# A fused decoder layer: mask tiles turned ahead and kept in DRAM, a wider first pair in the last block, split casts shared with ScalarE

**Trace summary.** One profiled execution on the slowest core, in us unless ns is written; L12 is line 12 of the kernel. 1 busy time (PEld: TensorE's weight loads), 2 busy tenths in 40 slices (PEclk: granted clock), 3 DMA queues, 4 the chain that ended last, 5 costly groups with the idle time before them and its releaser, 6 DMA issues. The chain is left out here.

```text
span 2139.2 us, 28328 instructions
## 1 busy us (share of the span) xinstructions
PE 1747.2 (82%) x9640; PEld 831.2 (39%) x9640; DVE 1415.2 (66%) x2922; ACT 1149.4 (54%) x1580; POOL 793.8 (37%) x529
## 2 busy tenths in 40 slices
PE   5989878888888888888886679999999984499990
PEld 4556532222322332233221344333333323388880
DVE  6233288998899889988986867888888814011112
ACT  1222124888788878887885325656656660122220
POOL 3065142676567656665660531111010002300006
PEclk9999967999999999999999779999999995699995
DMA  5966143353322332242210232110100020155534
GB/s 160 105 229 240 55 130 105 99 172 105 91 73 79 111 90 71 78 110 78 77 31 8 89 105 62 35 35 18 36 18 10 1 85 25 46 196 205 190 129 118
DMA packets 138241, 197.94 MB, mean 93 GB/s; under 512 B 15265, under 2 KB 108841, under 8 KB 138110
## 3 DMA queue, kind: packets, MB, share of 16 engines
q1 hardware_dynamic: 133758, 185.21, 29.8%
q0 software_dynamic: 4352, 11.09, 1.7%
HBM read 157.73 MB, written 39.69 MB: 92 GB/s over the span
## 5 line engine op out<-in xcount | busy, mean ns | idle before, releaser
L792 DVE CUSTOM_DVE_ANT_0 pS<-pS,k_mem 128x800 f32<-128x800 f32 (+1 forms) x512 | 500.0, 1007 | 66.2 <-PE pS L616 62.9
L745 ACT ACTIVATE probsT_mem<-probsT_mem 128x1024 f32<-128x1024 f32 (+1 forms) x416 | 436.0, 1051 | 20.7 <-DVE probsT_mem L810 18.5
L661 PE MATMUL pV<-probsT_mem,v_aug 128*17 128x512 f32 (+4 forms) x2944 | 369.3, 574 | 0.9 <-ACT probsT_mem L745 0.9
L734 ACT ACTIVATE probsT_mem<-pS 128x1024 f32<-128x1024 f32 (+3 forms) x320 | 273.2, 896 | 150.1 <-PE pS L646 80.2
L616 PE MATMUL pS<-k_mem,qm_mem 115*128 115x512 bf16 (+2 forms) x1024 | 278.5, 356 | 88.3 <-DVE xnT L792 73.9
L934 POOL TENSOR_TENSOR probsT_mem<-probsT_mem,x_mem 128x1024 f32<-128x1024 f32 x120 | 283.7, 2364 | 151.5 <-ACT probsT_mem L732 146.5
L732 ACT ACTIVATE probsT_mem<-pM 128x512 f32<-128x512 f32 (+1 forms) x390 | 232.5, 596 | 89.2 <-PE pM L646 76.5
L934 POOL TENSOR_TENSOR probsT_mem<-probsT_mem,xnT 128x1024 f32<-128x1024 f32 (+1 forms) x75 | 177.3, 2364 | 104.4 <-ACT probsT_mem L732 98.3
L616 PEld LDWEIGHTS pS<-k_mem,qm_mem 115*128 115x128 bf16 x1024 | 67.8, 99 | 356.7 <-DVE xnT L792 221.5
L795 DVE TENSOR_REDUCE x_mem<-pT 128x1 f32<-128x512 f32 x253 | 166.4, 684 | 23.1 <-PE pT L616 22.4
L646 PE MATMUL pS<-qm_mem,k_mem 115*128 115x512 bf16 (+3 forms) x640 | 176.3, 349 | 2.6 <-ACT probsT_mem L734 1.2
(11 more groups left out here) (216 smaller groups left out, 2574.1 us busy)
## 6 DMA issues: line engine op xcount, KB each, us to landing
k_mem<-in_L_ffn_fc_w SPq DMA_DIRECT2D x32, 1024.0 KB, 8.0
k_mem<-mask SPq DMA_DIRECT2D x64, 400.5 KB, 3.2
k_mem<-mask SPq DMA_DIRECT2D x64, 400.0 KB, 3.2
k_mem<-in_mask_1x1xSxS_fk SPq DMA_DIRECT2D x16, 800.5 KB, 4.4
mask<-k_mem SPq DMA_DIRECT2D x16, 800.5 KB, 4.2
xnT<-mask SPq DMA_DIRECT2D x48, 256.0 KB, 3.3
qm_mem<-cq_parts SPq DMA_DIRECT2D x112, 64.0 KB, 3.2
k_mem<-fk_parts SPq DMA_DIRECT2D x112, 64.0 KB, 2.3
```

Source lines behind the costliest of these rows:

```text
L661: mm = pe.matmul(pV[r * OW:r * OW + VW, off:QB], v_aug[0:rows, kt, GH * g + r, :], st.probs_of[0:rows, what % 4, r, off:QB], start=kt == 0 ...
L734: act.activation(out, scores, ACT.Exp, scale=-1.0).then_inc(st.probs, 1)
L745: act.activation(out, out, ACT.Exp, scale=-1.0).then_inc(st.probs, 1)
L792: dve.tensor_tensor_reduce(scores, scores, mask, 1.0, FAR, ALU.add, ALU.min, out)\
```

**Old kernel.**

- time, median of 3: 2147.97 us (2142.92 to 2147.97)
- the profiled execution's own time / its span: 2140.78 / 2139.2 us
- TensorE (matmul) busy: 1747.2 us, 82%
- VectorE busy: 1415.2 us, 66%
- ScalarE busy: 1149.4 us, 54%
- GpSimd busy: 793.8 us, 37%
- mean granted TensorE clock: 0.93
- VectorE in 850 to 900 us (cross attention, no turns): 48.53 of 50 us
- VectorE in 950 to 1000 us (a turn in most slots): 40.65 of 50 us
- ends of blocks 0 to 3 (ScalarE copies `pV` out): 407.65, 454.99, 502.32, 558.33 us
- ScalarE's copy of one turned tile: 0.60 us
- ScalarE before each item of the split at 1209 to 1230 us: 0.57 to 0.79 us idle, ended by the store of parts to DRAM

**Computes.**

```python
x = x + attn(layernorm(x))                    # one head, causal
# cross attention: q from layernorm(x), k and v from ctx_1024
qh, kh, vh = split_heads(q @ Wq + bq), split_heads(k @ Wk + bk), split_heads(v @ Wv + bv)   # 16 heads of 16
logits = einsum('bhqd,bhkd->bhqk', qh, kh) / sqrt(16) + mask * -1e9        # mask (2048, 1601)
x = x + (softmax(logits) @ vh) @ Wo + bo
x = x + ffn_block(layernorm(x))               # causal heads, top-2 of 16 experts
```

**Patch.** Turns for the next queries (39 tiles) run one in three slots from slot 13 on. ScalarE copies each to a staging area in the unused part of `causal`, SyncE stores it to DRAM (`mask2T`), and in the last block of a query group loads the tile into its place, two slots after the old one's last use. In the last block heads 0 and 1 go together through a two-bank unit of `pS` ("first_pair"), and VectorE adds the mask to two pairs instead of three parts. In the splits, the cast of every odd item is done by ScalarE after the next item's evacuation. One line is added on GpSimd: before the memsets for the third stage it waits for the last normalisation.

```diff
+        mask2T = nc.dram_tensor("mask2T", [KC * (NQB - 1), P, QB], F32).ap()
...
+        def act_second(act, n):
+            w = split_items[n][3]
+            act.wait_ge(part_rest, n + 1)
+            act.activation(s_parts[:, n % SB, 1, 0:w], s_rest[:, n % SB, 0:w], ACT.Copy).then_inc(part_second[1], 1)
...
                ins.then_inc(part_full, 1)
+                if n % 2 == 0 and n > items[0]:
+                    act_second(act, n - 1)
+            act_second(act, items[-1])
...
                dve.tensor_tensor(rest, s_full[:, n % SB, 0:w], s_parts[:, n % SB, 0, 0:w], ALU.subtract)\
-                   .then_inc(part_op, 1)
-                dve.wait_ge(part_op, 2 * n + 1)
-                dve.tensor_copy(s_parts[:, n % SB, 1, 0:w], rest).then_inc(part_op, 1)
+                   .then_inc(part_rest, 1)
+                if n % 2 == 0:
+                    dve.wait_ge(part_rest, n + 1)
+                    dve.tensor_copy(s_parts[:, n % SB, 1, 0:w], rest).then_inc(part_second[0], 1)
...
-                pool.wait_ge(part_op, 2 * n + 2)
+                pool.wait_ge(part_second[n % 2], n // 2 + 1)
...
             def turn_in(self, slot):
                 if self.masked and slot < KC - 2:
                     return slot + 2
-                n, kt = self.chunk(max(slot - 3, 0))
-                if self.masked and slot >= 3 and BLOCKS[n][1] == NG - 1 and BLOCKS[n][0] < NQB - 1:
-                    return KC * (BLOCKS[n][0] + 1) + kt
+                if self.masked and slot >= KC and slot % 3 == 1 and (slot - KC) // 3 < KC * (NQB - 1):
+                    return KC + (slot - KC) // 3
                 return None
...
-            def by_dve(self, slot, part):
-
-
-                return part == 1 or slot >= self.first[-2]
-
-            def dve_count(self, slot, part):
-
-                return sum(self.by_dve(s, p) for s in range(slot + 1) for p in range(3) if (s, p) <= (slot, part))
-
-            def copy_count(self, slot, part):
-
-                return sum(not self.by_dve(s, p) for s in range(slot + 1) for p in range(3) if (s, p) <= (slot, part))
+            def last_block(self, slot):
+
+
+                return self.masked and slot >= self.first[-2]
+
+            def scores_count(self, slot, part):
+                over = max(0, slot - self.first[-2]) if self.masked else 0
+                return self.parts * (slot - over) + over + (1 if self.last_block(slot) else part + 1)
 
             def steps(self, slot):
                 yield from (("score", item) for item in self.quarter(slot, 0))
-                yield "chunk", 0
+                yield ("first_pair", slot) if self.last_block(slot) else ("chunk", 0)
                 if self.turn_in(slot) is not None:
                     yield "turn", self.turn_in(slot)
...
                 yield from (("score", item) for item in self.quarter(slot, 2))
-                if self.masked:
+                if self.masked and not self.last_block(slot):
                     yield "chunk", 2
-                    if slot:
-                        yield "probs", (slot - 1, 0)
+                if self.masked and slot:
+                    yield "probs", (slot - 1, 0)
                 if slot >= self.lag
...
+        turned_stage = causal[:, BANK:3 * BANK].bitcast(F32)
+
+        def mask_here(eng, n, kt):
+
+
+            j = KC * (BLOCKS[n][0] - 1) + kt
+            if j < 0:
+                wait_freed(eng, B, "turn", kt)
+            else:
+                eng.wait_ge(B.turned_in[j % 2], 16 * (j // 2 + 1))
...
+                if kind == "first_pair":
+                    n, kt = st.chunk(slot)
+                    rows = st.rows(kt)
+                    if kt == 0:
+                        wait_freed(pe, st, "shifts", n)
+                    k = y_claim(pe, st, y)
+                    for r in range(2):
+                        mm = pe.matmul(y_bank(st, k)[0:rows, r * QB:(r + 1) * QB],
+                                       st.keys[0:CROWS, GH * BLOCKS[n][1] + r, kt * P:kt * P + rows],
+                                       st.q[0:CROWS, n % 3, r, :], start=True, stop=True)
+                    mm.then_inc(st.y_full, 1)
...
                     if what >= KC:
-                        last = st.first[NG * (what // KC) - 1] + kt
-                        act.wait_ge(st.dve_added, st.dve_count(last, 1))
-                        act.wait_ge(st.pool_added, last + 1)
+                        if what > KC:
+                            act.wait_ge(st.turned_out, 16 * (what - KC))
+                        out = turned_stage
                     else:
                         act.wait_ge(part_last, N_CK + N_CQ)
-                    act.activation(mask_turned(kt)[0:rows, :], y_bank(st, k)[0:rows, 0:QB], ACT.Copy)\
+                        out = mask_turned(kt)
...
-                elif kind == "chunk" and st.masked and st.by_dve(slot, what):
+                elif kind == "first_pair" or kind == "chunk" and st.masked and what == 1:
                     n, kt = st.chunk(slot)
                     rows = st.rows(kt)
-                    heads = st.heads_of(what)
-                    wait_freed(dve, st, "turn", KC * BLOCKS[n][0] + kt)
+                    first = kind == "first_pair"
+                    mask_here(dve, n, kt)
                     if slot >= 4:
                         dve.wait_ge(st.values, slot - 3)
-                    dve.wait_ge(st.scores, 3 * slot + what + 1)
-                    dve.tensor_tensor(st.probs_of[0:rows, slot % 4, heads[0]:heads[-1] + 1, :],
-                                      part_bank(st, what)[0:rows, :, :],
-                                      mask_turned(kt)[0:rows, :].unsqueeze(1).to_broadcast([rows, len(heads), QB]),
-                                      ALU.add).then_inc(st.dve_added, 1)
+                    if first:
+                        k = y_taken(dve, st, y)
+                        scores, pair = y_bank(st, k).rearrange("p (h q) -> p h q", h=2), slice(0, 2)
+                    else:
+                        dve.wait_ge(st.scores, st.scores_count(slot, 1))
+                        scores, pair = part_bank(st, 1), slice(2, 4)
+                    ins = dve.tensor_tensor(st.probs_of[0:rows, slot % 4, pair, :], scores[0:rows, :, :],
+                                            mask_turned(kt)[0:rows, :].unsqueeze(1).to_broadcast([rows, 2, QB]),
+                                            ALU.add)
+                    ins.then_inc(st.y_free[k % st.units] if first else st.dve_added, 1)
...
+                if kind == "chunk" and what == 1:
+                    if turned is not None:
+                        rows = st.rows(turned % KC)
+                        wait_freed(sp, st, "turn", turned)
+                        sp.dma_start(mask2T[turned - KC, 0:rows, :], turned_stage[0:rows, :])\
+                          .then_inc(st.turned_out, 16)
+                        turned = None
+                    n, kt = st.chunk(max(slot - 2, 0))
+                    if slot >= 2 and BLOCKS[n][1] == NG - 1 and BLOCKS[n][0] < NQB - 1:
+                        j, rows = KC * BLOCKS[n][0] + kt, st.rows(kt)
+                        sp.wait_ge(st.dve_added, slot - 1)
+                        sp.wait_ge(st.pool_added, slot - 1)
+                        sp.wait_ge(st.turned_out, 16 * (j + 1))
+                        if j >= 2:
+                            sp.wait_ge(st.turned_in[j % 2], 16 * (j // 2))
+                        sp.dma_start(mask_turned(kt)[0:rows, :], mask2T[j, 0:rows, :]).then_inc(st.turned_in[j % 2], 16)
+                if kind == "turn" and what >= KC:
+                    turned = what
...
             pool.wait_ge(norms[3].rstd, 1)
+            pool.wait_ge(norms[3].xn, NT)
             heads_clear(pool, C)
```

More of the change, by code:

```diff
@@ L147, in decoder_program @@
         wT_done, wT_ready = sem("wT_done"), sem("wT_ready")
-        part_mm, part_full, part_op, part_last = map(sem, ["part_mm", "part_full", "part_op", "part_last"])
+        part_mm, part_full, part_rest, part_last = map(sem, ["part_mm", "part_full", "part_rest", "part_last"])
+        part_second = [sem("part_second_d"), sem("part_second_a")]
         part_out = [sem(f"part_out{n}") for n in range(SB)]
@@ L379, in __init__ @@
                 self.y_num = {"score": 1, "turn": 1, "shifts": GH // self.unit_banks, "heads": 1,
-                              "headsT": 2 // self.unit_banks, "project": 2 // self.unit_banks}
+                              "headsT": 2 // self.unit_banks, "project": 2 // self.unit_banks, "first_pair": 1}
                 self.keys_len = S if causal_keys else SC
@@ L388, in __init__ @@
                 self.y_full = sem(name + "_y_full")
-                self.y_free = [sem(f"{name}_y_free{n}") for n in range(3)]
+                self.y_free = [sem(f"{name}_y_free{n}") for n in range(3 if causal_keys else 2)]
                 self.min_ready = sem(name + "_min_ready")
@@ L400, in __init__ @@
                     self.copied = sem(name + "_copied")
```

(30 more changed lines are left out.)

**Forecast.** The prediction took VectorE as the bound in the cross attention. Its terms gave 2148 - 6.5 - 6 - 1.5 = 2134 us, with the turns at 0; range 2119 to 2145 us.

**After the run.** The edit saved 0.58% of the run time.

The changed kernel takes 2133.91 us (median of 4, 2132.89 to 2134.14), the kernel before in the same comparison 2147.97 us (2142.92 to 2148.44): ratio 0.9942, 95% interval 0.9929 to 0.9955. The two medians differ by 14.1 us; the ratio is estimated from all executions and stands for 12.5 us (0.0058 x 2147.97). The profiled executions are closer to each other: spans of 2139.2 us before and 2132.5 us after. That profile of before is one of its shortest executions (in a later comparison 23 of them went from 2140.81 to 2148.77 us), so a second profile of the unchanged kernel, with a span of 2145.2 us, stands beside it in the table.

A forecast was written before the change was run, and what follows sets the result against it.

The forecast's parts named there:

- The turns: Cross attention: 39 holes on VectorE, about 0.7 us each, move to other chunks; 27 us stay, a gain of 0.
- the copies to and from DRAM have slack: Cross attention, moved mask tiles: their stores and loads have many chunks of slack; no time was charged for them.
- queueing on SyncE: Cross attention: 39 stores and 39 loads delay mask-row loads, VectorE waits 0.4 us each; 31 us lost, 2165 us; slower 0.05.
- The last block: End of cross attention: a chunk of 3.01 us falls to 2.5 with two wide additions; 13 x 0.5 = 6.5 us gained.
- The wait of the memsets: Before the third stage: 16 normalisations on VectorE fall from 11.45 to 5.4 us with GpSimd's memsets held back; 6 us gained.
- The splits: Splits: odd casts moved to ScalarE, which also waits for the slot's store; the four-slot loop hardly shortens, 1.5 us gained.
- The sum: Whole kernel: the forecast gains taken off the time before, 2148 - 6.5 - 6 - 1.5 = 2134 us.

**Why the prediction came out near, and which steps of it did not hold.**

The prediction was 2134 us, the kernel takes 2133.91; that they agree to 0.1 us is luck, as is shown below. The main cause of the gain is two small edits away from what the change is mostly about: the wider first pair in the last block and the wait of GpSimd's memsets. With these two alone on the kernel before, the ratio is 0.9940 (0.9927 to 0.9954) and the time 2133.25 us; the whole change has 0.9942. Spreading the turns (1.0009 alone) and moving the casts (1.0007 alone) bring no gain.

**The turns, forecast as a gain of 0.** The reasoning was that a turn, TensorE's transpose of one mask tile, takes one of two double-bank units, so that VectorE stands still for one score matmul (0.6 to 0.7 us) wherever the turn is. The mechanism held: in the kernel after TensorE stood idle for 0.50 us before such a matmul until VectorE had given back its unit, and VectorE then waited 0.72 us. (Of the 1.3 and 8.8 us that the prediction read as waits for score matmuls 1.1 and 8.7 were such waits, which changes little.) With the turns alone spread, the kernel measured 1.0009 (1.0000 to 1.0017), and VectorE's idle time before its score reductions from 310 to 1160 us went from 62.3 to 66.0 us. The step that failed is that the copies to and from DRAM have slack: one store was issued behind 4 MB of zeros and three weights, and ScalarE waited 4.6 us for it (4.2 in the whole change), with one staging tile to write to. In the whole change its block took 56.04 us, 5.0 more than another block with five turns. The prediction named queueing on SyncE as the way to a slower kernel, with VectorE held up for mask rows at each of the 78 stores and loads, 31 us in all; VectorE waited for mask rows 0.8 us in the whole change. That blocks 1 to 13 came out only 0.9 us longer is partly luck: without the late store they would have been about 4 us shorter than in the profile of before, an estimate from these lengths. Where those 4 us come from is open; the same blocks differ by up to 2.3 us between profiles with the turns in their old place.

**The last block, forecast as 6.5 us.** The reasoning was that two wide additions on VectorE take the place of three and a hole of 0.58 us. Held: a chunk takes 2.46 us instead of 3.01, the block 30.3 instead of 36.3.

**The wait of the memsets, forecast as 6 us.** The reasoning was that GpSimd's memsets slow the normalisations of VectorE beside them. Held in size: 16 normalisations took 11.45 us with the memsets and 5.26 without, and the operations that read PSUM do not notice the memsets (7.31 and 7.33 us). With that line alone the kernel measured 0.9966, 7.3 us. The Trainium skill (SBUF — State Buffer, "SBUF: two separate sides") explains this kind of slowdown: VectorE in a mode that uses two ports and GpSimd share a pair of ports under an exclusive lock that is held for a whole instruction. The traces agree: four of the 16 normalisations took 1.90 to 1.97 us, each beside one memset of 1.80 to 1.84 us, the twelve others 0.40 us. At 0.33 us from start to start the four would have taken 1.3 us instead of 7.5 (1181.36 to 1188.86 us), which is the whole gain of 6.2 us.

**The splits, forecast as 1.5 us.** Here the projections are cut into three bf16 parts per item, and every second cast went from VectorE to ScalarE. This term failed, by its size: the 28.12 us from the first to the last subtraction became 28.06, and with the casts alone moved the kernel measured 1.0007 (0.9995 to 1.0019). The reason was in the prediction but not taken to its end. An item's slot comes free when its parts have landed in DRAM, ScalarE waits for that (0.65 us before every second item), and an odd item's cast now stands behind the next item's evacuation. What VectorE saved it now waits for ScalarE (1.1 to 1.2 us for each pair of items).

**The sum, 2148 less 14.** Here a step is missing: the clock of TensorE behind the last block. The terms came from a profile of 2139.2 us and were taken off a median of 2148 us, as if the two were one state of affairs. They were not. From the profiled execution of before to that of after only 6.7 us went away, although the last block and the normalisations gave 12.2. By the end of block 14 2.5 were lost, 2.1 of them already by the end of block 0, which lies between 407.65 and 410.23 us in the eight profiles. Between the last block and the third stage, where TensorE ran at half clock, 4.2 were lost, and 1.2 came back behind it. The projection took 3.72 us at the full clock, 5.19 in the kernel after. In a second profile of the unchanged kernel, 2145.2 us long, the same projection took 6.61 us, and the way from the last block to the third stage 7.2 us more than in the first. From that profile to the one after it is 12.7 us:

| | us |
|---|---|
| up to the end of block 14 | +2.7 |
| last block | -6.0 |
| normalisations | -6.2 |
| rest of the way to the third stage (projection, transposes and split at the clock of the moment) | -3.0 |
| behind it | -0.2 |

So the total came out close because its two large terms held, because the loss of 2.7 us and the gain of 3.0 that it had no term for nearly cancelled, and because the median that it started from was 2147.97 us, where the second profile's execution took 2146.81. The gain of 1.5 us in the splits did not come. The single parts fit the missing step: the wider pair alone took 10.5 us off and the wait alone 7.3, together they take 12.9 off (0.0060 x 2147.16), not 17.8. By the medians it is 9.9, 6.2 and 13.9; with intervals of about 2.8 us to either side of each part this is near the noise. Of the pair's 10.5 us its profile shows 6.7 in the block and about 3 behind it at the clock of the moment (125.3 us to the third stage, against 128.4 in the second profile of before).

In both profiles of the unchanged kernel TensorE's granted clock falls to 0.50 behind the last block, in one before the projection runs, in the other only behind it. The Trainium skill (TensorE: Matmul & The Clock Gate, "What's actually happening") says that the chip's activity window runs freely, so that the same kernel meets it at another phase from run to run. The two profiles of before agree: they reach the end of the last block within 0.2 us of each other, then they have clocks of 1.00 and 0.64 from 1160 to 1165 us. Why the kernels with the wider pair scatter less (2132 to 2138 us) than before (2141 to 2149 us) was not tried; a projection that begins soon after a last block in which TensorE is busier is one guess.

**What to carry to other kernels.**

A hole that comes from a scarce buffer belongs to the operation that takes the buffer: moving the operation to another place moves the hole. Another buffer, or an independent instruction ahead of the wait, may close it; neither was tried here. Where two engines slow each other, look at single instructions and not at their mean: one that lasts as long as the other engine's instruction beside it was held up by it. Here the memsets were moved next to operations that read PSUM, which they did not slow, and this one line gave half of the change's gain (6.2 of 12.2 us in the profiles). Before terms from a profile are taken off a median, check that the profiled execution is a typical one, or take the difference from executions at the same clock.

**What the runs showed of the hardware that was not expected.**

- The unchanged kernel took 2140.8 to 2148.8 us in 23 executions. Its two profiles differ by 6.0 us in span, and 7.2 us arise in 130 us between two stages, where the granted clock was 1.00 in one and 0.64 and 0.50 in the other; 16 matmuls took 3.72 or 6.61 us.
- A store of 256 KB whose predecessors on the queue were 4 MB of zeros and three weights kept its staging tile busy from 481.39 to 488.29 us; none of the other 38 turned tiles had ScalarE waiting for a store.
- A GpSimd memset on 3 partitions (1.80 to 1.84 us) held up one fp32 normalisation of VectorE on 128 partitions for its whole length, although it writes another tensor: four took 1.90 to 1.97 us beside four memsets, and twelve 0.40 us behind them. Operations of VectorE that read PSUM took the same time with and without the memsets (7.33 and 7.31 us for 16).
